# Sixteen weight rests moved from GpSimd to VectorE in a four-block sequence kernel

### What does this kernel compute?

```python
x = x + L0(x, cond)   # causal "convolution" with cond, softplus/tanh gates, linear scan over time
x = x + L1(x, cond)   # sigmoid forget/input gates, cumulative products and sums over time
x = x + L2(x, cond)   # mixture: 2 shared experts (silu) + top 2 of 8 routed experts (gelu)
x = x + L3(cond, x)   # recurrence over 64 steps: h = tanh(h*leak + sigmoid(h@Wh.T + z@Wz.T + b) * z)
...
for e in range(N_SHARED):                       # the shared experts of L2
    h = jax.nn.silu(x_flat @ s_w1[e].T) * (x_flat @ s_w3[e].T)
    shared_out = shared_out + h @ s_w2[e].T
```

### What was edited?

POOL only rounds the pieces. DVE takes all rests: five ahead of its first scan (`w0` to `w4`), one behind it (`w5`), two at the slices 0 and 1 of the first shared tile, and one at slice 5 of every shared tile, for pieces that POOL rounds at slice 2 of that tile. TensorE waits for six instead of eight rests ahead of the shared products, and for the seventh and eighth at the second products that read them.

```diff
-        DVE_STEPS = "scan0 out0 0.0 scan1 out1 scan2 3.0 4.0 0.1 out2 5.0 scan3 out3 6.0 scan4 3.1 4.1 out4 scan5 5.1 scan6 out5 scan7 out6 6.1 0.2"
-
-        def late_splits(T, c):
-
-            return {(0, 0): LATE[1:3], (0, 2): LATE[3:4], (NT - 1, 0): LATE[4:6], (NT - 1, 1): LATE[6:8]}.get((T, c), [])
+        DVE_STEPS = "w0 w1 w2 w3 w4 scan0 w5 out0 0.0 scan1 out1 scan2 3.0 4.0 0.1 out2 5.0 scan3 out3 6.0 scan4 3.1 4.1 out4 scan5 5.1 scan6 out5 scan7 out6 6.1 0.2"
+
+        def late_piece(T, c, at):
+
+            return LATE[T:T + 1] if c == at else []
...
             pool.wait_ge(te_product, 1)
-            splits = [0]
-
-            def split_weight(k):
-                splits[0] += 1
+            def round_weight(k):
                 parts = weight_parts(k)
                 pool.wait_ge(s_weight[k], 16 * len(parts))
                 for hi_, _, whole, _ in parts:
                     last = pool.tensor_copy(hi_, whole)
                 last.then_inc(weight_rounded, 1)
-                pool.wait_ge(weight_rounded, splits[0])
-                for hi_, lo_, whole, _ in parts:
-                    last = pool.tensor_tensor(out=lo_, in0=whole, in1=hi_.bitcast(f32), op=ALU.subtract)
-                last.then_inc(weight_split, 1)
 
             for k in EARLY[0:6]:
-                split_weight(k)
+                round_weight(k)
...
-            for k in EARLY[6:8] + LATE[0:1]:
-                split_weight(k)
+            for k in EARLY[6:8]:
+                round_weight(k)
...
-                    for k in late_splits(T, c):
-                        split_weight(k)
+                    for k in late_piece(T, c, 2):
+                        round_weight(k)
...
-            l0_walk(DVE_STEPS, front_dve, scan=l0_scan, out=l0_out)
+            def rest_weight(q):
+                dve.wait_ge(weight_rounded, q + 1)
+                for hi_, lo_, whole, _ in weight_parts((EARLY + LATE)[q]):
+                    last = dve.tensor_tensor(out=lo_, in0=whole, in1=hi_.bitcast(f32), op=ALU.subtract)
+                last.then_inc(weight_split, 1)
+
+            l0_walk(DVE_STEPS, front_dve, scan=l0_scan, out=l0_out, w=rest_weight)
...
                     shared_dve(c, T, between)
+                    if T == 0 and c in (0, 1):
+                        rest_weight(len(EARLY) - 2 + c)
+                    for k in late_piece(T, c, 5):
+                        rest_weight(len(EARLY) + T)
...
             def w2(c, T):
+                if T == 0 and c % 4 == 0:
+                    pe.wait_ge(weight_split, len(EARLY) - 1 + c // 4)
...
-            pe.wait_ge(weight_split, len(EARLY))
+            pe.wait_ge(weight_split, len(EARLY) - 2)
```

### What did one profiled run look like?

How to read it: one execution, slowest core, us unless ns; L and a number is a source line. 1 busy time by engine, 2 the same in 40 slices (tenths; PEclk the granted TensorE clock), 3 DMA queues, 4 the chain that set the end, 5 groups by cost and what they waited for, 6 DMA issues and landing times. The chain is left out here.

```text
span 870.8 us, 15024 instructions
## 1 busy us (share of the span) xinstructions
PE 761.6 (87%) x5216; PEld 667.3 (77%) x5216; DVE 596.2 (68%) x1093; ACT 414.2 (48%) x835; POOL 374.2 (43%) x397
## 2 busy tenths in 40 slices
PE   6858667899999999999996986986998999899896
PEld 6836346778887878888884865986998898899665
DVE  2467965988888788878889552543875776586374
ACT  2377715456565645555551413332554455355143
POOL 2593332533332333433338073775542442452462
PEclk9998859999999999989997997997999999999999
DMA  9960069000000000000010225894434442542211
GB/s 365 410 251 2 1 236 343 1 1 25 1 25 1 25 0 25 1 25 1 1 38 0 73 84 166 251 294 149 138 100 147 127 140 95 155 122 91 77 58 43
DMA packets 64249, 89.06 MB, mean 102 GB/s; under 512 B 5552, under 2 KB 53552, under 8 KB 64176
## 3 DMA queue, kind: packets, MB, share of 16 engines
q1 hardware_dynamic: 57744, 71.13, 23.7%
q0 software_dynamic: 6144, 16.79, 6.0%
q10 hardware_dynamic: 288, 0.17, 0.1%
HBM read 47.18 MB, written 40.89 MB: 101 GB/s over the span
## 5 line engine op out<-in xcount | busy, mean ns | idle before, releaser
L1350 PE MATMUL PS<-xh,w13h 128*128 128x512 f32 x256 | 105.2, 411 | 6.8 <-DVE xl L1114 5.4
L1351 PE MATMUL PS<-xl,w13h 128*128 128x512 f32 x256 | 103.6, 405 | 0.0
L1352 PE MATMUL PS<-xh,w13l 128*128 128x512 f32 x256 | 102.9, 402 | 0.0
L694 POOL TENSOR_TENSOR cnd<-cnd,gates 128x512 f32<-128x512 f32 x16 | 22.8, 1425 | 176.4 <-ACT cnd L857 176.4
L744 POOL DMA_INDIRECT sorted_x<-ring,slot_of x64 | 63.2, 988 | 55.3 <-DVE slot_of L1195 24.7
L876 ACT ACTIVATE hh<-hbuf 128x512 fp32r<-128x512 f32 x64 | 40.2, 629 | 91.9 <-DVE hbuf L1123 86.3
L1107 DVE TENSOR_TENSOR hlo<-hbuf,hh 128x512 fp32r<-128x512 f32 x64 | 53.9, 842 | 37.5 <-ACT hh L876 37.5
L777 POOL TENSOR_TENSOR o<-z,hid 128x128 f32<-128x128 f32 x64 | 32.0, 500 | 107.1 <-ACT hid L941 107.0
L1226 DVE TENSOR_TENSOR bl<-PS,bh 128x512 fp32r<-128x512 f32 (+1 forms) x48 | 32.1, 668 | 66.4 <-ACT bh L906 66.4
L759 POOL DMA_INDIRECT picked<-sorted_y,slot_by_step x64 | 62.9, 982 | 28.7 <-issue 27.1
L1644 PEld LDWEIGHTS PS<-hid,whT 128*128 128x128 f32 x512 | 62.1, 191 | 16.5 <-ACT hid L941 16.5
(11 more groups left out here) (216 smaller groups left out, 2329.3 us busy)
## 6 DMA issues: line engine op xcount, KB each, us to landing
sorted_x<-zero SPq DMA_DIRECT2D x4, 2944.0 KB, 19.5
rows_in<-sorted_x SPq DMA_DIRECT2D x44, 256.0 KB, 3.5
sorted_y<-by SPq DMA_DIRECT2D x44, 256.0 KB, 2.5
w_raw<-in_wst_dram SPq DMA_DIRECT2D x10, 512.0 KB, 12.9
Xs<-in_xs_dram SPq DMA_DIRECT2D x8, 512.0 KB, 9.8
Tz<-in_tz_dram SPq DMA_DIRECT2D x8, 512.0 KB, 10.8
xT<-in_xt_dram SPq DMA_DIRECT2D x8, 512.0 KB, 12.1
x_rows<-rowbuf SPq DMA_DIRECT2D x16, 256.0 KB, 2.4
```

Source lines behind the costliest of these rows:

```text
L1350: pe.matmul(o, wh, bh, start=first, stop=False, **kw)
L1351: pe.matmul(o, wh, bl, start=False, stop=False, **kw)
L1352: return pe.matmul(o, wl, bh, start=False, stop=last, **kw)
```

### What were the times without the change?

| | |
|---|---|
| median of 3 runs | 873.21 us (871.63 to 874.55) |
| the profiled execution | 872.64 us |
| its span | 870.8 us |
| TensorE (PE) busy, mean granted clock | 761.6 us (87%), 0.945 |
| VectorE (DVE) busy | 596.2 us (68%) |
| ScalarE (ACT) busy | 414.2 us (48%) |
| GpSimd (POOL) busy | 374.2 us (43%) |

### What was expected?

It took POOL's weight subtractions beside a busy DVE as the bound. Gains in the first stage, shared start, first tile and turn to the last tile came to 18.4 us, less 2: net 16.4, giving 856.8 us, range 849 to 864.

### What happened to the run time?

The edit saved 0.96% of the run time.

The kernel with the change takes 863.72 us (median of 4 runs, 863.47 to 867.64) against 873.88 us of the kernel before (4 runs beside it), a ratio of 0.9904, 95% interval 0.9876 to 0.9933. It is faster by 10.2 us, 1.2%; the forecast was 16.4 us, and 863.72 us stands at the upper edge of the range 849 to 864 us. The execution that was profiled is the slowest of the four, 867.64 us with a mean granted clock of 0.938; the three others had 0.948 to 0.953. Its trace is therefore about 4 us longer than the median.

What follows compares the result with a forecast made beforehand.

Steps and rivals of the forecast that it cites:

- rests in the shared tiles that don't hide: Shared stage: ten subtractions moved to DVE, most within TensorE's lag of three slices; 2 us of the gain given back.
- the start with the cast and `xl`: First stage 6.2 us gained; start of shared products 2.1 us from xl and about 0.6 for the cast beside it.
- The five rests ahead of the first scan: First stage: five subtractions on DVE take 6.2 us where it idles 5.71 us, so 0.5 us is added.
- the cast ahead of `xl`: Start of the shared stage: about 0.6 us gained for the cast beside the rests xl.
- The first tile: First shared tile: 1.5 us gained, an estimate, for one POOL subtraction amid DVE's work.
- The turn to the last tile: Turn to last tile: xl alone 3.0 us, the hlo before it as much again, and the low clock: 8 us gained.

Runs made afterwards that it cites:

- the late half alone: Against the kernel before, only the eight late rests go to VectorE at slice 5; GpSimd rounds and subtracts the early pieces as before; 865.63 us, ratio 0.9898.

### Why was the prediction right in its direction and wrong in its size?

**The main cause of the gain** is that POOL's subtractions no longer shut DVE out on the paths that TensorE waits for: in the first stage with the start of the shared products, and at the turn to the last tile. The kernel takes 863.72 us instead of 873.88. In the traces the start, up to the rests `xl` of the shared products' first input, is 10.3 us shorter, tile 6 of the eight (0 to 7) with the turn to the last one 4.7 us shorter. DVE's operations in the first stage went from 2.38 and 2.59 us to 0.48 and 0.42, the pairs of rests `xl` from 3.42 and 4.29 us to 1.29. **The main cause of the shortfall** is where the new rests lie on DVE. With the eight late rests at slice 7 instead of slice 5 of their tiles, and nothing else changed, the kernel takes 853.86 us; with all ten later rests in one gap of DVE in the first tile, and POOL's rounding of the late pieces just before, 853.45 us. So about 10 us of some 20 were lost to their place.

**The step that failed.** The prediction allowed 2 us for rests in the shared tiles that don't hide, since TensorE's second products run three slices behind the first. They cost about 10 us by the medians (863.72 us against 853.86 with the eight late ones behind the turn). In tiles 1 to 5 alone the changed kernel is 8.3 us longer (247.2 against 238.9 us) in the profiled execution. The lag of three slices protects TensorE in the middle of a tile, not at its end: there the last three slices are worked off one behind the other, and the last `hlo` ends TensorE's wait. The rest of 1.22 us at slice 5 makes that wait 1.80 us instead of 1.19 at the turn behind each of tiles 1 to 5. A tile with no low clock takes 46.5 us before and 47.3 us with the rest at slice 5 (seen in the kernel with the late half alone), 0.8 us for each, 4 us for five. Over the five tiles TensorE is idle for 9.0 instead of 5.9 us.

**The clock is the remainder.** TensorE was granted half the full clock, 1.2 instead of 2.4 GHz, for short stretches that cost about 1.5 us each (tiles of 46.5, 48.1 and 49.7 us with none, one and a double one of them). Tiles 1 to 5 had seven such in the changed kernel's profiled execution and four, counting the double one as two, before. One of the changed kernel, at the turn behind tile 1; the columns are busy time of PE, PEld, DVE, ACT and POOL, then the clock:

```profile
224.00:226.00 2.00, 0.65 (x3) 0.57 (x4) 1.40 (x3) 0.57 (x2) 0.00 (x0) 1.00 0.00 0
226.00:228.00 2.00, 2.00 (x8) 1.68 (x7) 1.97 (x3) 0.00 (x0) 0.00 (x0) 0.53 0.00 0
228.00:230.00 2.00, 2.00 (x12) 1.99 (x11) 2.00 (x2) 0.01 (x1) 0.00 (x0) 0.61 0.04 8
```

TensorE stood idle for 1.80 us, worked on, and fell to half clock. The kernel before has its wait of 1.18 us at this turn, and no fall. The Trainium skill, "TensorE: Matmul & The Clock Gate", "What's actually happening", has the clock at 1.2 GHz after idleness. The trace agrees with it only in part: this fall has a wait of 1.80 us ahead of it, but others, before the change too, began 8 to 11 us behind the turn amid products without a gap.

The place of the falls tells what the longer wait brings. At the turns behind tiles 0 to 5, a fall began within 1.5 us behind the wait at nine of the twelve turns with a wait of 1.80 us (the changed kernel and the one with the late half alone), and at none of the 24 turns with 1.2 to 1.6 us in the four other kernels. Of the changed kernel's seven falls in tiles 1 to 5 three are of this kind; the other four, amid products, are as many as before the change. Three falls more and five longer tiles of 0.8 us, 4.5 and 4 us, make up about the 8.3 us. The number of the falls amid products is not settled: with the same wait there were five in tiles 1 to 5 with all late rests in the first tile, and two with them at slice 7. That the changed kernel's median lies 3.9 us below its profiled execution, at a mean clock of about 0.95 instead of 0.938, says that part of the 8.3 us may be that execution's own.

**The first stage: a fair sum, for partly the wrong reasons.** 8.9 us were forecast for the start with the cast and `xl`, 10.3 us came. The five rests ahead of the first scan take 7.5 us, not 6.2, because POOL's roundings stand beside them (three take 1.72 instead of 1.22 us each), so that the scan starts 2.9 us later instead of 0.5. Against that, what follows gained more: the cast ahead of `xl` 0.8 us, not 0.6, and the second scan ends 5.1 us earlier. From there to the gates the lead grows to 7.0 us; the kernel before has a mean granted clock of 0.74 from 62 to 75 us, the changed one 1.00 in the same work. The forecast had no term for this clock.

The gain of this stage is not that of the early rests alone, as the halves of the change show. With only the early rests moved, the kernel takes 874.04 us against 874.41, no gain: the start is 4.0 us shorter, and the first tile 4.2 us longer. POOL's one subtraction that was left fell on the first scan, which took 2.19 instead of 0.69 us. With only the late ones moved it takes 865.63 us, and its start is 6.7 us shorter: 4.5 us before `xl` (0.8 of it the cast), as POOL's ninth subtraction no longer lies beside the second scan (its last operation 0.48 instead of 2.38 us) and the clock is 1.00 there too, and 2.1 us in `xl` itself. What a shut-out costs depends on where POOL's instruction happens to fall, not only on how many are left. That the sum came within 1.4 us of the measured start is luck in part: a delay that was too small and a gain that was too small offset each other.

**The first tile went the other way.** 1.5 us were forecast as gain, 2.4 us were lost. Its subtraction at slice 2 is gone, and with it an idle stretch of TensorE of 3.2 us near the end of the tile, which stands in both kernels with that subtraction, while the others have at most 0.8 us there. But rests of DVE stand at slices 0 and 1, the second of them on the path: it takes 1.75 us beside POOL's product of 128x512, and the `hlo` behind it 1.75 instead of 1.22 us; TensorE then waits 5.87 instead of 4.15 us for ScalarE's gates. Over the tile TensorE's idle time even falls by 0.7 us, from 10.2 to 9.5. What makes the tile longer is the clock: a mean of 0.85 instead of 0.91, and 3.1 us more of busy time for the same products. Why the clock was lower there is not shown. With all ten later rests in slice 0 of this tile, where DVE waits 10.43 us for `hh` in the changed kernel, the wait for the gates is 4.15 us again and the tile takes 62.2 instead of 66.8 us; with only the late rest moved to slice 7 it takes 64.4 us.

**The turn to the last tile.** 8 us were forecast for tile 6, 4.7 us came, and 1.2 us more in the last tile. The mechanism was right: beside POOL's subtractions the last three `hlo` of the tile had taken 2.82, 2.59 and 2.59 us, and TensorE had stood idle for 3.15, 1.90 and 0.96 us; they take 0.68 and 0.69 us now. With no late rest there on either engine the tile takes 44.1 us, 9.5 less than before. The changed kernel has its own rest of 1.2 us at slice 5 there, TensorE waits 2.15 us behind it, and the clock falls again.

### What carries over to other kernels?

Work that one engine does beside another's critical chain costs what it shuts out, and moving it costs what it delays: look for the place where the receiving engine truly waits (here 10.43 us in one slice, or the stretch right behind the turn of tile), not for the place nearest to where the data is ready. A lag of some slices hides a late operation only until the loop is drained; read the wait at the end of the loop before counting on it. And undo each half of a change before crediting it: here one half alone was worth nothing, though the trace showed it faster where it acted.

### What did the hardware show that was not expected?

- A DVE operation of two SBUF inputs beside a POOL subtraction ended a fixed time behind POOL's: 0.28 us for those that take 0.41 or 0.48 us alone, 0.54 to 0.55 us for those that take 0.69 us alone. One with an input in PSUM was not held: two `xT` of 128x512 took 1.41 us beside a subtraction and without one.
- POOL's rounding stretched too: two casts beside DVE's three rests took 3.60 us instead of about 2.1, and the rests 5.17 us instead of 3.7. Both engines lost.
- Stretches of half clock, 1.5 us lost in each, came amid gapless products too. Right behind a turn of tile they came with a wait of 1.80 us at nine of twelve turns, with waits of 1.2 to 1.6 us at none of 24.
